# Causal mask of the second layer's weights: two matmuls a slot exchanged for a GpSimd select behind the exponential

**Trace summary.** The page is one execution under the profiler, slowest core; times in us unless marked ns, Lnnn a source line. Parts: engine busy times, 40 slices in busy tenths (PEclk is TensorE's granted clock), DMA queues, the critical chain, the costliest instruction groups (busy, mean ns, idle before and its releaser), DMA issues.

```text
span 1188.6 us, 19124 instructions
## 1 busy us (share of the span) xinstructions
PE 1039.8 (87%) x6701; PEld 665.6 (56%) x6701; DVE 933.5 (79%) x1425; ACT 645.4 (54%) x1208; POOL 309.2 (26%) x371
## 2 busy tenths in 40 slices
PE   6669999999977787889989987999998999999987
PEld 6457877878833433454554454465455446456454
DVE  6847888888648788679999999889989998664534
ACT  3647667757354443455646654655645663563732
POOL 2057454655040420321232042042032131000000
PEclk9669999999988777899999999998999999999998
DMA  6758767778246416235534534443642451230010
GB/s 176 225 179 258 219 214 240 227 238 234 84 151 148 176 64 156 83 97 116 132 112 125 135 120 116 106 136 101 139 122 95 130 113 38 42 68 29 20 47 18
DMA packets 99788, 155.40 MB, mean 131 GB/s; under 512 B 27144, under 2 KB 56144, under 8 KB 99632
## 3 DMA queue, kind: packets, MB, share of 16 engines
q1 hardware_dynamic: 76560, 77.50, 24.9%
q0 software_dynamic: 22976, 76.43, 21.1%
q10 hardware_dynamic: 160, 0.26, 0.1%
HBM read 127.41 MB, written 13.64 MB: 119 GB/s over the span
## 4 chain that ended last, share of the span: by engine, by line
PE 31%; DVE 21%; issue 8%; ACT 6%; DMA 4%; SPq 1%; POOL 0%; DVEq 0%; ACTq 0%
PE bank L1337 8%; DVE neg_max L1933 4%; DVE sc_state L305 3%; ACT probs L1668 3%; PE bank L1366 3%; PE bank L1429 2%; PE bank L1387 2%; DMA dens<-o 2%; PE bank L1424 2%; PE bank L1343 2%; DMA q_all<-turned_rows 1%; DVE sc_y L322 1%; DVE sc_ub L315 1%; PE bank L1420 1%; DVE sc_ub L298 1%
## 5 line engine op out<-in xcount | busy, mean ns | idle before, releaser
L1668 ACT ACTIVATE probs<-bank 128x1024 f32<-128x1024 f32 (+1 forms) x192 | 168.9, 880 | 231.6 <-PE bank L1343 160.8
L1933 DVE TENSOR_REDUCE neg_max<-bank 128x2 f32<-128x1024 f32 (+3 forms) x256 | 202.2, 811 | 90.0 <-PE bank L1343 58.7
L1337 PE MATMUL bank<-q_all,kk 49*128 49x512 f32 (+3 forms) x1024 | 198.7, 486 | 37.1 <-ACT probs L1668 26.6
L215 POOL DMA_DIRECT2D sc_bc_wide<-scan_bc x128 | 72.9, 571 | 395.5 <-DVE sc_ub L298 198.9
L1337 PEld LDWEIGHTS bank<-q_all,kk 49*128 49x128 f32 x1024 | 85.3, 191 | 132.8 <-ACT probs L1668 62.8
L802 PE MATMUL bank<-xcol,wst 128*128 128x256 f32 x624 | 149.7, 384 | 0.6 <-ACT xcol L864 0.6
L305 DVE TENSOR_TENSOR_SCAN sc_state<-sc_a,sc_ub 128x1024 f32<-128x1024 f32 x64 | 145.9, 2279 | 0.0
L1387 PE MATMUL bank<-kr,q_all 48*128 48x512 f32 (+3 forms) x512 | 113.0, 476 | 28.9 <-DVE neg_max L1933 28.6
L923 POOL DMA_INDIRECT xrow<-sorted_in,token_of x78 | 103.7, 1330 | 118.2 <-PE bank L789 63.1
L802 PEld LDWEIGHTS bank<-xcol,wst 128*128 128x128 f32 x624 | 114.1, 193 | 13.6 <-issue 0.9
L948 DVE SCALAR_TENSOR_TENSOR hid<-bank,wst,gel 128x256 f32<-128x256 f32 x156 | 67.3, 473 | 37.1 <-issue 23.8
(11 more groups left out here) (341 smaller groups left out, 1727.4 us busy)
## 6 DMA issues: line engine op xcount, KB each, us to landing
sc_bc_wide<-scan_bc POOLq DMA_DIRECT2D x128, 512.0 KB, 5.0
wst<-in_wexp SPq DMA_DIRECT2D x39, 512.0 KB, 3.9
rec_wide<-head_recips SPq DMA_DIRECT2D x31, 256.0 KB
p_t<-gates_turned SPq DMA_DIRECT2D x14, 512.0 KB, 6.5
q_all<-p_t SPq DMA_DIRECT2D x48, 128.0 KB, 4.4
q_all<-q_kind SPq DMA_DIRECT2D x46, 128.0 KB, 4.2
sorted_out<-xrow SPq DMA_DIRECT2D x7, 640.0 KB, 6.6
rows_all<-in_x SPq DMA_DIRECT2D x8, 256.0 KB, 5.2
```

Source lines behind the costliest of these rows:

```text
L1337: mm(bank[1][:, par, at:at + n], kk[rows, b % 2, kt * P:(kt + 1) * P], q_all[rows, quad // 2 % 3, pair, kt * P:L].bitcast(F32), start=(at ...
L1668: af(probs[:, slot % RING, :, 0:width], bank[1][:, :, 0:width], ACT.Exp, scale=0.125).then_inc(s["p_ready"], 1)
L1933: last = v.tensor_reduce(neg_max[:, quad % 2, pr:4:2, i], bank[0][:, :, at:at + (i + 1) * P], AX, ALU.max, negate=True)
```

**Timings so far.**

- median of 3 runs: 1193.34 us (1191.76 to 1200.7)
- profiled execution, its own time and its span: 1190.68 us, 1188.6 us
- mean granted clock of TensorE: 0.943 of full speed
- first and last masking of the slots' scores: 400.4 us, 1144.7 us
- TensorE (PE) busy: 1039.8 us, 87%
- VectorE (DVE) busy: 933.5 us, 79%
- ScalarE (ACT) busy: 645.4 us, 54%
- GpSimd (POOL) busy: 309.2 us, 26%

**Reference program.**

```python
    x = L0_attn_x
    xn = _layernorm(x, axis=-1)
    s = _L0_attn_ref(xn, ...)            # scan over the 512 positions, 16 states for each of 128 channels
    g = _silu(_L0_ffn_ref(xn, ...))      # 8 experts, the two best a row
    x = x + s * g
    xn = _layernorm(x, axis=-1)
    s = _L1_attn_ref(xn, ...)            # one head, causal
    g = _silu(_L1_ffn_ref(xn, ...))
    return x + s * g

    # in _L1_ffn_ref, H = 16 heads, D = 64, t = 512
    att = jnp.einsum('bhqd,bhkd->bhqk', q, k) / jnp.sqrt(jnp.float32(D))
    mask = jnp.tril(jnp.ones((t, t), dtype=bool))
    att = jnp.where(mask, att, jnp.float32(-jnp.inf))
    att = jax.nn.softmax(att, axis=-1)
    y = jnp.einsum('bhqk,bhkd->bhqd', att, v)
```

**Patch.** The mask of the slots' scores is no longer added by TensorE. `scores` now signals ScalarE itself, and GpSimd sets the upper triangle of each diagonal tile of `probs` to zero after the exponential (`cut`, an affine select in place on 128 x 2 x 128 elements: once in the slots of two kinds of key group, twice in those of the third). `weigh` waits for `cut` in place of the exponential, stands at the end of the even slots in place of behind the mask of the maxima (the very last one excepted), and `probs` is a ring of four. The gather of the experts' rows for a sequence is spread over four slots, two calls in each, from three slots earlier on (for the first two sequences all eight calls stand in one slot). Some pieces of the scan's work move by one to eighteen slots, and of an expert's three up projections the order is turned round. To make room, a table goes and two small row buffers share one tile; the renamings for that and the list of semaphores are left out below.

```diff
@@ -1001,7 +999,7 @@
 SLOTS = 24
 
 WHEN = dict(
-    gather=-27, fetch=-23, weigh_first=-23, combine=-22, silu0=-21, end0=-20, roots=-20, norm=-19, turn_xn=-18, scale=-18, turn_xr=-17,
+    gather=-30, fetch=-23, weigh_first=-23, combine=-22, silu0=-21, end0=-20, roots=-20, norm=-19, turn_xn=-18, scale=-18, turn_xr=-17,
     key=-16, queries0=-15, rows0=-14, latents0=-13, values=-13, queries1=-12, latents1=-11,
     ahead_load=-28, ahead=-21, ahead_exp=-10, ahead_ln=-8, ahead_add=-6, ahead_store=-9, ahead_put=-4,
     qk1=-6, scores1=-5, turn1=-3, average1=1,
...
@@ -1014,15 +1012,15 @@
 ONLY_FIRST = {"bc", "store", "dt", "log", "make_dt", "x"}
 SCAN_PIECES = {
     10: dict(fetch=(-16, None), bc=(-14, 6), store=(-13, None), dt=(-8, 5), log=(-6, None), make_dt=(-4, None), x=(-3, 7),
-             z=(10, 5), gate=(32, None), out=(34, 7)),
-    18: dict(fetch=(-21, None), bc=(-15, 6), store=(-14, None), dt=(-15, 7), log=(-14, None), make_dt=(-4, None), x=(-1, 7),
-             z=(2, 5), gate=(32, None), out=(33, 7)),
-    2: dict(fetch=(-28, None), bc=(-23, 6), store=(-22, None), dt=(-6, 5), log=(-5, None), make_dt=(-4, None), x=(-1, 6),
-            z=(1, 6), gate=(32, None), out=(33, 6)),
+             z=(12, 6), gate=(32, None), out=(36, 7)),
+    18: dict(fetch=(-10, None), bc=(-15, 6), store=(-14, None), dt=(-15, 7), log=(-14, None), make_dt=(-4, None), x=(-1, 7),
+             z=(4, 6), gate=(32, None), out=(34, 6)),
+    2: dict(fetch=(-10, None), bc=(-23, 6), store=(-22, None), dt=(-6, 5), log=(-5, None), make_dt=(-4, None), x=(-1, 6),
+            z=(4, 6), gate=(32, None), out=(34, 7)),
 }
 LEAD = 8
 LAST_SLOT = SLOTS * B - 1
-RING = 3
+RING = 4
 HEADS_KEPT = 5
 ROWS_KEPT = 3
 
...
@@ -1058,10 +1056,11 @@
         q_all = sb("q_all", [P, 3, 4, L], F32R)
         q_kind = sb("q_kind", [P, 3, L])
         neg_max = sb("neg_max", [P, 2, 4, J])
-        turned_rows = sb("turned_rows", [32 + J * E, 2, P])
-        neg_max_t, gates_t = turned_rows[0:4 * J, :, :], kk[32:32 + E, 0, :]
+        turned_rows = t["scan"]["bc_rows"]
+        neg_max_t = turned_rows[2 * NS + J * E:2 * NS + J * E + 4 * J, 0:2 * P].rearrange("r (q p) -> r q p", q=2)
+        gates_t = kk[32:32 + E, 0, :]
         pick_two = kk[32:32 + E, 1, :]
-        gates_rows = turned_rows[32:32 + J * E, 0, :]
+        gates_rows = turned_rows[2 * NS:2 * NS + J * E, 0:P]
         probs = sb("probs", [P, RING, 2, L])
         o = sb("o", [P, HEADS_KEPT, L])
         dens, recs, rec_wide = sb("dens", [P, 16]), sb("recs", [P, 16]), sb("rec_wide", [P, L])
...
@@ -1112,7 +1111,7 @@
 
         def hidden_at(b, n):
 
-            return (MT + 1) * b + (1, 3, 4, 5, 2)[n]
+            return (MT + 1) * b + ((1, 5, 4, 3, 2) if b < B - 1 else (1, 3, 4, 5, 2))[n]
 
         def x2_of(b):
             return x2[:] if b < B - 1 else xn[:, b % ROWS_KEPT, :, :]
...
@@ -1140,6 +1139,8 @@
 
             for b in range(SCANNED, B):
                 after, bank_of = SCAN_PIECES[scan_start(b) % SLOTS][what]
+                if b == B - 1 and what == "out":
+                    after -= 1
                 if slot == scan_start(b) + after and not (b >= AHEAD and what in ONLY_FIRST):
                     return b, bank_of
 
...
@@ -1334,8 +1335,9 @@
                         n = L - kt * P
                         for par in range(2):
                             rows = slice(64 * par, 64 * par + KD)
-                            mm(bank[1][:, par, at:at + n], kk[rows, b % 2, kt * P:(kt + 1) * P],
-                               q_all[rows, quad // 2 % 3, pair, kt * P:L].bitcast(F32), start=(at == 0), stop=False)
+                            last = mm(bank[1][:, par, at:at + n], kk[rows, b % 2, kt * P:(kt + 1) * P],
+                                      q_all[rows, quad // 2 % 3, pair, kt * P:L].bitcast(F32), start=(at == 0), stop=(kt == key_groups[kg][-1][0]))
+                    last.then_inc(s["st_psum"], 1)
 
                 def masked(to, table, starts):
 
...
@@ -1345,15 +1347,9 @@
                     return mm(to.rearrange("p (a w) -> p a w", w=P)[:, first:second + 1:second - first, :], t["ident16"][:],
                               table[:].unsqueeze(1).to_broadcast([P, 2, P]), start=False, stop=True)
 
-                def mask_scores(slot):
-                    kg = slot % 6 // 2
-                    for par in range(2):
-                        last = masked(bank[1][:, par, :], t["mask_t16"], [at for _, at in key_groups[kg]])
-                    last.then_inc(s["st_psum"], 1)
-
                 def weigh(quad, kg):
                     b = quad // 4
-                    pe.wait_ge(s["p_ready"], 6 * quad + 2 * kg + 2)
+                    pe.wait_ge(s["cut_ready"], 6 * quad + 2 * kg + 2)
                     if kg == 0:
                         if quad >= 1:
                             pe.wait_ge(s["o_ready"], quad)
...
@@ -1501,13 +1497,10 @@
                         scores(slot)
                     if 0 <= quad < QUADS:
                         maxima(quad, j)
-                    if 0 <= slot < SLOTS * B:
-                        mask_scores(slot)
                     if 0 <= quad < QUADS:
                         mask_maxima(j)
-                    if slot % 2 == 0 and 2 <= slot <= SLOTS * B:
-                        quad, kg = divmod(slot // 2 - 1, KG)
-                        weigh(quad, kg)
+                    if slot == SLOTS * B:
+                        weigh(QUADS - 1, KG - 1)
                     if slot == LAST_SLOT + 1:
                         down_part(B - 2, 1, bk(5))
                         last_reciprocals()
...
@@ -1596,9 +1589,9 @@
                     if (b := due(slot, "ups_a")) is not None and b < B - 1:
                         up_part(b, 0, 6)
                     if (b := due(slot, "ups_b")) is not None and b < B - 1:
+                        up_part(b, 3, 7)
+                        up_part(b, 2, 6)
                         up_part(b, 1, 5)
-                        up_part(b, 2, 6)
-                        up_part(b, 3, 7)
                     if (b := due(slot, "turn_gates")) is not None and b < B - 1:
                         pe.wait_ge(s["gates_ready"], b + 1)
                         to = claim(6, s["gates_t_ready"], b + 1)
...
@@ -1653,6 +1646,9 @@
                         to = claim(5, s["moe_ready"], B - 1)
                         pe.wait_ge(s["hm_ready"], B - 1)
                         down_part(B - 2, 0, to)
+                    if slot % 2 == 0 and 2 <= slot < SLOTS * B:
+                        quad, kg = divmod(slot // 2 - 1, KG)
+                        weigh(quad, kg)
 
             @block.scalar
             def _(act):
...
@@ -1862,9 +1858,21 @@
             def _(pool):
                 link = chain_of(pool, s["pool_chain"])
                 g_ = nc.gpsimd
+
+
+                def cut(slot):
+
+                    pool.wait_ge(s["p_ready"], slot + 1)
+                    for _, at in key_groups[slot % 6 // 2]:
+                        rows = probs[:, slot % RING, :, at:at + P]
+                        last = g_.affine_select(rows, rows, [[0, 2], [1, P]], ALU.is_ge, 0.0, base=0, channel_multiplier=-1)
+                    last.then_inc(s["cut_ready"], 1)
+
                 for slot in range(SLOT0, SLOT1):
+                    if 0 <= slot < SLOTS * B:
+                        cut(slot)
                     if slot == LAST_SLOT + 1:
-                        pool.wait_ge(s["p_ready"], SLOTS * B)
+                        pool.wait_ge(s["cut_ready"], SLOTS * B)
                         g_.tensor_copy(pick_two.rearrange("e (n w) -> e n w", n=E),
                                        c["ident"][32:32 + E, 32:32 + E].unsqueeze(2).to_broadcast([E, E, 64])).then_inc(s["pick_ready"], 1)
                         pool.wait_ge(s["pick_ready"], 1)
...
@@ -1877,12 +1885,12 @@
                             if at == (SCANNED, 2) and what == 0:
                                 pool.wait_ge(q_in[0], 96)
                             scan.load_rows(pool, *at, what, (s["ahead_bc_out"], 16 * (B - AHEAD)) if at[0] >= AHEAD else None)
-                    if (b := due(slot, "gather")) is not None:
-                        if b == 1:
-                            pool.wait_ge(s["grow_parts"], J)
-                        elif b >= 2:
-                            pool.wait_ge(s["grow_ready"], b - 1)
-                        for j in range(J):
+                    for j in range(J):
+                        if (b := due(slot - j if slot > 0 else slot, "gather")) is not None:
+                            if b == 1 and j == 0:
+                                pool.wait_ge(s["grow_parts"], J)
+                            elif b >= 2 and j == 0:
+                                pool.wait_ge(s["grow_ready"], b - 1)
                             for k in range(2):
                                 g_.indirect_dma_start(
                                     out=expert_out[:, k, j, :], out_offset=None, in_=ys,
```

(18 more changed lines are left out.)

**After the run.** Slower: a run takes 1.1% more time than it did.

The changed kernel takes 1207.01 us (median of 4 runs, 1203.07 to 1208.84) against 1193.03 us of the kernel before (1191.76 to 1200.7): a ratio of 1.0112, 95% interval 1.0075 to 1.0149. It is slower by about 1.1%, where 1162 us had been forecast.

A forecast was written before the change was run, and what follows sets the result against it. It took TensorE and VectorE together to bound the slots: up to 57 us could go, VectorE's cap left about 36, less 5 for VectorE's slowing by GpSimd, giving 1162 us, 8 times in 10 between 1135 and 1195.

The forecast's parts named there:

- up to 57 us of TensorE: TensorE in the slots: about 30 us of mask matmuls plus 26.6 us of the scores' wait for the exponential could go.
- VectorE would let 36 of them through: Whole kernel: VectorE keeps all its work and caps the gain, leaving about 36 us over the three stretches.
- GpSimd would cost 5: VectorE beside GpSimd's selects: 5 us taken off the gain for VectorE's slowing.
- 30 us of TensorE's matmuls: Slots' masks: 64 slots with a 256-wide pair at 0.23 us, 128 with half the width at 0.12 us.
- 26.6 us of its waits for the exponential: Scores: the exponential no longer stands behind the maxima and their wait for VectorE, so the next scores find it done.
- VectorE's mean share from 500 to 980 us: First stretch: VectorE busy for 437.1 us of 480, keeping all its work and so capping the gain.
- 5 us ahead of 500 us, 20 from there to 980, and 10 to 12 behind it: Gain by stretch: early slots some 5 us, VectorE-capped stretch 20, 43 slots behind the scan 10 to 12.
- the 95% that were assumed: VectorE from 500 to 980 us: at 95% busy its 437 us need 460, 20 us less.
- the cut has most of a slot's time before the weighing wants it: GpSimd's selects before the weighing: some 130 us in all against 3.9 us a slot, with four buffers instead of three.
- 64 us was named as the way to a slower kernel: Selects slow VectorE and hold the weighing back: 64 us more, about 1221 us; slower by over 1% had chance 0.11.
- 0.25 had been named: Slower case: each of GpSimd's 256 selects costs VectorE 0.25 us.
- The spread gather and the moved pieces of the scan: Experts' row gather and the scan's shifted work: counted as nothing.

**Why the prediction was wrong.**

The prediction was that the kernel would fall to 1162 us, since up to 57 us of TensorE would go, VectorE would let 36 of them through, and GpSimd would cost 5. Measured were 1207.0 us. The main cause is that the select on GpSimd brought two costs which together are larger than the gain of the masks (11 us): the work of the selects (about 12 us) and the weighing's move to the ends of the slots, without which TensorE stands waiting for the selects (about 18 us). The account, each step by a run, as ratios to the kernel before turned into us, each step with an interval of 4 to 5 us to either side (the runs were made on two chips, so bare medians are not subtracted):

| what is changed | ratio | step |
|---|---|---|
| the scores' masks left out of the kernel before, nothing else | 0.9906 | -11 us |
| and the gather, pieces of the scan and up projections in their new places, and the ring of four | 0.9861 | -5 us (the intervals overlap) |
| and the weighing at the slots' ends | 1.0015 | +18 us |
| and the selects: the whole change | 1.0112 | +12 us |

**The gain of the masks, put at 57 us and then capped at 36, is 11.** This is the step that failed first. 30 us of TensorE's matmuls and 26.6 us of its waits for the exponential were counted as time, and the only limit set against them was VectorE's mean share from 500 to 980 us. With the scores' masks left out of the kernel before, and nothing else, TensorE's busy time fell by 16 us (1039.8 to 1023.7). The scores' wait for the exponential, which was to go, fell by less than 4 (26.6 to 22.9), and TensorE's wait for VectorE at the maxima grew from 28.9 to 35.5 us. All parts of the sum came out smaller. The forecast had 5 us ahead of 500 us, 20 from there to 980, and 10 to 12 behind it, where it counted 43 slots and 50 exponentials begin. By the starts of the scores in the two traces, the same slots became shorter by 0.1, 7.5 and 4.3 us.

One slot shows how the time of a mask can become a wait. The rows are the scores of slot 11 of a sequence, the matmuls of the maxima, and the scores of slot 12, in the kernel before:

```profile
639.98 0.70 PE L1337 MATMUL bank<-q_all,kk 49*128 49x256 f32 x4
641.36 0.50 PE L1387 MATMUL bank<-kr,q_all 48*128 48x384 f32 x4 [0.68 <-DVE neg_max L1933]
...
644.87 1.13 PE L1337 MATMUL bank<-q_all,kk 49*128 49x512 f32 x4
```

and without the scores' masks:

```profile
636.11 0.70 PE L1337 MATMUL bank<-q_all,kk 49*128 49x256 f32 x4
637.60 0.50 PE L1388 MATMUL bank<-kr,q_all 48*128 48x384 f32 x4 [0.79 <-DVE neg_max L1932]
...
641.00 1.13 PE L1337 MATMUL bank<-q_all,kk 49*128 49x512 f32 x4
```

Both times the next scores start after 4.89 us: the wait for VectorE is 0.11 us longer. The exponential did come earlier, as was reckoned, but in the slots where it moved most the next scores were not waiting for it. As means over five sequences (the second to the sixth), with 24 slots a sequence, in us:

| slot | from its exponential to the next: before, without | from its scores to the next: before, without |
|---|---|---|
| 10 | 3.02, 1.41 | 2.40, 2.30 |
| 11 | 6.56, 8.16 | 6.23, 6.30 |
| 13 | 3.70, 2.62 | 2.69, 2.43 |
| 14 | 5.90, 7.25 | 6.51, 6.61 |

The exponentials of the slots 11 and 14 start 1.6 and 1.1 us sooner after the one ahead, and the exponentials behind them follow 1.6 and 1.4 us later; the scores keep nearly their old distances. VectorE was at 92% of the stretch from 500 to 980 us in that run, not at the 95% that were assumed. The granted clock fell from 0.98 to 0.96 there besides, and the 1024 matmuls of the weighing, which nobody changed, took 96.5 us in all in place of 92.9. How the missing 25 us divide between such waits and the clock was not separated.

**The weighing's new place was priced at nothing; it costs about 18 us.** With the selects left out and the weighing at the slots' ends the kernel took 1192.0 us (ratio 1.0015), with it behind the maxima 1176.8 us (0.9861). With the gather, the pieces of the scan and the up projections in their old places the same step, together with the ring of four, is from 0.9906 to 1.0053, or about 17 us. The timeline of TensorE in a slot 16 shows one way in which that happens. First with the weighing in its old place (L1362 is the weighing, L1394 turns the maxima, L1420 are three up projections, the first of which waits for ScalarE to clear the bank of the turned maxima):

```profile
662.14 1.07 PE L1362 MATMUL bank<-probs,vaug 128*32 128x384 f32 x16
663.14 0.28 PE L1394 MATMUL bank<-c_ident,neg_max 128*16 128x128 f32 x1
664.85 2.84 PE L1420 MATMUL bank<-work_b,c_wu 128*128 128x512 f32 x6 [1.43 <-ACT sc_bc_rows L1674]
```

The same slot with the weighing at its end:

```profile
658.03 0.27 PE L1394 MATMUL bank<-c_ident,neg_max 128*16 128x128 f32 x1
659.99 4.54 PE L1420 MATMUL bank<-work_b,c_wu 128*128 128x512 f32 x6 [1.69 <-ACT sc_bc_rows L1676]
664.46 1.07 PE L1362 MATMUL bank<-probs,vaug 128*32 128x384 f32 x16
```

The windows of these two stretches, first the old place, then the end (the granted clock is the third number from the right):

```profile
662.10:667.70 5.60, 4.17 (x27) 1.64 (x25) 5.54 (x7) 2.64 (x4) 0.66 (x2) 1.00 0.18 54
...
658.30:664.50 6.20, 4.51 (x11) 1.54 (x12) 5.51 (x7) 1.60 (x3) 1.29 (x2) 0.72 0.21 60
```

The wait for ScalarE is there both times. But the weighing no longer stands ahead of it, doing 1.07 us of work while ScalarE gets on; it comes behind, and is added. And after the wait, 1.69 us in place of 1.43, the six matmuls take 4.54 us in place of 2.84: the granted clock from 658.3 to 664.5 us is 0.72 on the mean, the lower of its two levels (1.2 GHz) for a good half of it, while it is 1.00 in the slot above. From its scores to the next, slot 16 takes 7.77 us in place of 6.56 on the mean of five sequences, slot 22 7.77 in place of 6.71. The Trainium skill, "TensorE: Matmul & The Clock Gate", section "What's actually happening", says that a gate in front of the array sets the clock by how busy TensorE has lately been; the two rows of the up projections agree as far as the two speeds go, 4.54 and 2.84 us for the same six matmuls. That it was the somewhat longer wait which lowered the clock is not shown. Besides, ScalarE waits at the end of each quad for the last weighing, 30.0 us with the weighing at the ends and 2.8 us without; its later work stands behind that wait. How the 18 us are shared between these was not separated, and the two traces show only part of them: the profiled execution with the weighing in its old place was the slowest of its four (1184.4 us), and from the first to the last scores the slots take 743.7 us with the weighing at the ends and 734.0 without.

The forecast had said that the cut has most of a slot's time before the weighing wants it. That held, but only through this move: TensorE waited 2.0 us for the selects. With the weighing left in its old place and the selects kept, it waited 30.5 us and the kernel took 1230.2 us.

**GpSimd's disturbing of VectorE was put at 5 us, and 64 us was named as the way to a slower kernel; the selects cost 12.** That the two engines get in each other's way was right, and the size lay between the two; the kernel became slower, but mostly by the weighing's move, which the forecast had priced at nothing. A select took 571 ns on the mean, near the 500 reckoned with. Cut down to 2 elements a partition, with every wait kept, they cost nothing that stands out (a ratio of 1.0032, against 1.0015 without any and 1.0112 with whole ones). VectorE's (DVE) busy time shows it, without selects, with tiny ones, with whole ones:

```profile
PE 1020.3 (86%) x6317; PEld 645.6 (54%) x6317; DVE 932.7 (78%) x1425; ACT 644.0 (54%) x1208; POOL 304.8 (26%) x370
...
PE 1018.3 (85%) x6317; PEld 643.5 (54%) x6317; DVE 933.2 (78%) x1425; ACT 644.1 (54%) x1208; POOL 394.7 (33%) x626
...
PE 1041.3 (86%) x6317; PEld 656.2 (54%) x6317; DVE 942.6 (78%) x1425; ACT 644.5 (53%) x1208; POOL 446.6 (37%) x626
```

The 9.9 us between the first and the last are 0.04 us for each of the 256 selects, where 0.25 had been named. By which way they become 12 us of the kernel's time was not followed. A pair of rows of the changed kernel:

```profile
688.11 1.70 DVE L321 TENSOR_TENSOR sc_y<-sc_y,sc_ub 128x1024 f32<-128x1024 f32 x1
...
688.30 1.77 POOL L1868 TENSOR_SCALAR_AFFINE_SELECT probs<-probs 128x256 f32<-128x256 f32 x2
```

The sum of two tiles takes 1.70 us beside two selects, and 1.21 us on the mean in the kernel before; the two selects take 1.77 us, where a single one is done in 0.40 us at its shortest. Both are held up. The Trainium skill, "SBUF — State Buffer", section "Who interferes with whom", says that a VectorE instruction with two inputs in SBUF contends with a GpSimd instruction that reads SBUF, through an interface that the two share. The trace agrees where it can be seen: the sums (L321) went from 1213 to 1264 ns on the mean, while the reductions of the maxima, which read a bank of PSUM alone, stayed at 810; the sums and differences that turn the queries (L1966 and L1967), of two tiles each, take 24.2 us in all with the selects and 21.7 without. Not every sum or product meets a select: the product ahead of the sum (L314), which reads two tiles as well, stayed at 1217 ns (1213 before).

**The spread gather and the moved pieces of the scan were counted as nothing, and that held nearly:** with them and the up projections undone and no selects the ratio was 1.0053 in place of 1.0015, so that they give some 4 us, at the edge of what the intervals tell apart. An expert's three up projections alone in their old order changed nothing that can be measured (1.0114 in place of 1.0112).

**Whether the low clock costs something of its own stays open.** It fell to 0.93 with the change. With matmuls of zeros added to TensorE's queue it came back to 0.95 from 500 to 980 us and to 1.00 behind the scan, and the kernel still took 1207.9 us. But these matmuls added 28 us to TensorE's busy time and 10 us to VectorE's wait for it, which may have spent what the clock gave back.

**What to carry to other kernels.**

Where engines hand slots to each other through shared banks, work taken from one engine can be worth far less than its shares of the busy time say (here 11 us, where 36 had been reckoned): look in single slots whether a wait for another engine grows by what was saved, and measure a slot by work that keeps its place in it. Before a link is added to a chain (here the select between exponential and weighing), ask which work must move to hide it, and which waits that work has been filling; that move may cost more than the link. Work on an engine that is little used was not free here, beside an engine busy for 90% of the time that reads the same memory: it cost 12 us.

**What the runs showed of the hardware.**

Six 128x512 f32 matmuls took 2.84 us at the full clock and 4.54 us in a stretch after a wait of TensorE where the granted clock was 0.72. An affine select of 128 x 256 f32 elements on GpSimd took 396 ns at its shortest, 407 at the median and 1884 at its longest, and one of 128 x 2 elements 177, 188 and 2236 ns: the longest cases do not come from the number of elements.
